# First attention layer: output weights as whole-number codes, scales applied to the products

**Trace summary.** One profiled execution on the slowest core, in us unless ns is written; L12 is line 12 of the kernel. 1 busy time (PEld: TensorE's weight loads), 2 busy tenths in 40 slices (PEclk: granted clock), 3 DMA queues, 4 the chain that ended last, 5 costly groups with the idle time before them and its releaser, 6 DMA issues.

```text
span 417.0 us, 6376 instructions; the slowest of 8 cores (406.9 to 417.0 us)
## 1 busy us (share of the span) xinstructions
PE 376.9 (90%) x1681; PEld 269.7 (65%) x1681; DVE 292.4 (70%) x441; ACT 240.3 (58%) x541; POOL 116.9 (28%) x96
## 2 busy tenths in 40 slices
PE   2899989999999779999699998788899989999996
PEld 1455544555566468788588876666668766787864
DVE  1787466776575998988858878665796358888733
ACT  4012334434675787976768887337384367888630
POOL 1012111100321112022021146744720086674501
PEclk9999999999999998999979999669999899999999
DMA  6999899978796999999999964962346037881000
GB/s 170 323 272 238 219 256 307 249 220 231 247 275 234 284 288 312 358 264 264 306 330 313 295 221 110 355 240 94 110 84 270 2 89 245 274 255 48 0 2 25
DMA packets 28754, 90.49 MB, mean 217 GB/s; under 512 B 4352, under 2 KB 5120, under 8 KB 28720
## 3 DMA queue, kind: packets, MB, share of 16 engines
q1 hardware_dynamic: 28720, 90.09, 70.9%
HBM read 89.81 MB, written 0.26 MB: 216 GB/s over the span
## 4 chain that ended last, share of the span: by engine, by line
PE 57%; DMA 14%; DVE 13%; issue 6%; ACT 4%; SPq 4%; DVEq 0%; POOL 0%; ACTq 0%; POOLq 0%
PE proj_bank L159 9%; DMA weights_raw<-weights_q 7%; DMA weights_raw<-weights_o 7%; PE y_bank L159 6%; PE y_bank L175 5%; DVE weights_split L275 5%; PE proj_bank L164 5%; PE proj_bank L175 4%; PE score_bank L768 4%; PE y_bank L164 4%; PE turn_bank L626 3%; PE probsT_bank L626 3%; PE outT_bank L790 3%; PE outT_bank L782 2%; SPq L583 2%
## 5 line engine op out<-in xcount | busy, mean ns | idle before, releaser
L257 ACT ACTIVATE weights_split<-weights_raw 128x1024 fp32r<-128x1024 f32 x114 | 116.5, 1054 | 30.8 <-DMA weights_raw<-weights_v 10.4
L267 POOL TENSOR_TENSOR weights_split<-weights_raw,weights_split 128x512 fp32r<-128x512 f32 x67 | 94.5, 1433 | 139.6 <-DVE masked_scores L1288 85.8
L275 DVE TENSOR_TENSOR weights_split<-weights_raw,weights_split 128x1024 fp32r<-128x1024 f32 (+1 forms) x89 | 116.4, 1345 | 11.0 <-ACT weights_split L257 9.2
L159 PE MATMUL proj_bank<-weights_split,contextT 128*128 128x512 f32 x160 | 43.9, 415 | 1.7 <-DVE weights_split L275 1.2
L175 PE MATMUL y_bank<-weights_raw,v_step 128*128 128x512 f32 x88 | 43.7, 597 | 0.0
L159 PE MATMUL proj_bank<-weights_split,xT 128*128 128x512 f32 x144 | 39.2, 416 | 2.1 <-DVE v_all L1398 1.0
L159 PE MATMUL y_bank<-weights_split,outT 128*128 128x512 f32 x144 | 37.1, 399 | 0.2 <-ACT outT L992 0.2
L159 PEld LDWEIGHTS proj_bank<-weights_split,contextT 128*128 128x128 f32 x160 | 30.5, 196 | 10.1 <-issue 3.8
L983 ACT ACTIVATE probs<-score_bank,neg_max 128x128 f32<-128x128 f32 x74 | 26.2, 368 | 14.6 <-DVE neg_max L1291 14.5
L159 PEld LDWEIGHTS proj_bank<-weights_split,xT 128*128 128x128 f32 x144 | 26.8, 196 | 8.0 <-issue 3.0
L159 PEld LDWEIGHTS y_bank<-weights_split,outT 128*128 128x128 f32 x144 | 27.1, 191 | 7.2 <-issue 0.7
(11 more groups left out here) (222 smaller groups left out, 656.3 us busy)
## 6 DMA issues: line engine op xcount, KB each, us to landing
weights_raw<-weights_q SPq DMA_DIRECT2D x50, 512.0 KB, 8.5
weights_raw<-weights_o SPq DMA_DIRECT2D x50, 512.0 KB, 6.9
weights_raw<-weights_k SPq DMA_DIRECT2D x24, 512.0 KB, 9.8
weights_raw<-weights_v SPq DMA_DIRECT2D x24, 512.0 KB, 9.6
head_mask<-in_position_bias SPq DMA_DIRECT2D x8, 256.0 KB, 8.7
head_mask<-in_scales SPq DMA_DIRECT2D x6, 256.0 KB, 7.9
kT_step<-in_scales SPq DMA_DIRECT2D x4, 256.0 KB, 9.0
weights_raw<-weights_moe_a SPq DMA_DIRECT2D x2, 512.0 KB, 6.3
```

What stands on the lines that cost most here:

```text
L159: pe.matmul(out, stationary(HI, kt), moving(part, kt), start=first and kt == 0 and part == HI, stop=False, skip_group_check=True)
L257: act.activation(self.split_tiles(n, HI, half * h, half * (h + 1)), self.raw_tiles(n, half * h, half * (h + 1)), ACT.Copy).then_inc(self.h ...
L267: pool.tensor_tensor(self.split_tiles(n, LO, t, t + 1), self.raw_tiles(n, t, t + 1), as_f32(self.split_tiles(n, HI, t, t + 1)), ALU.subtra ...
L275: dve.tensor_tensor(self.split_tiles(n, LO, a, z), self.raw_tiles(n, a, z), as_f32(self.split_tiles(n, HI, a, z)), ALU.subtract).then_inc( ...
```

**Starting point.**

| what | value |
| --- | --- |
| time, median of 2 runs | 425.23 us (422.24 to 428.22) |
| profiled execution, its own time | 418.49 us |
| span of the profiled execution, slowest core | 417.0 us |
| spans of the 8 cores | 406.9 to 417.0 us |
| TensorE matmul busy | 376.9 us (90%) |
| VectorE busy | 292.4 us (70%) |
| ScalarE busy | 240.3 us (58%) |
| GpSimd busy | 116.9 us (28%) |
| hardware DMA queue | 90.09 MB, 70.9% of 16 engines |
| chain that ended last | TensorE 57%, DMA 14%, VectorE 13% |

**Computes.**

```python
def _dequant(codes, scales):
    w = codes.astype(jnp.float32) - 8.0
    return w * jnp.repeat(scales, 128, axis=0)
...
q = hidden_states @ _dequant(q_codes, q_scales)   # k and v alike, 8 kv heads
q, k = _rope(q), _rope(k)
attn = jax.nn.softmax(einsum(q, k) * scale + causal, axis=-1)
out = einsum(attn, v)
return out @ _dequant(o_codes, o_scales)
...
x = x + _L0_attn_ref(_layernorm(x, axis=-1), ...)
```

**Patch.** Seven of the eight output blocks of the first layer are no longer dequantized in place. ScalarE writes code - 8 into a split slot (type fp32r), and the raw slot is free from then on. The attention output is kept as high and low halves, and TensorE multiplies each of its four 128-row parts, both halves, by the codes into a PSUM bank of its own (`part_banks`; `y_bank` serves the first and the fourth part). VectorE multiplies each of the four products by its row of scales, and GpSimd adds the four results to `x`. Of the four scale rows of such a block two are spread by TensorE and copied to SBUF by ScalarE, and two come by DMA; for all other code blocks TensorE spreads all four. The order of conversions on ScalarE and of work on VectorE in a step is changed to suit. The eighth output block stays as before.

```diff
-EARLY_ROWS = [9, 13, 19, 6 * KT]
-
-
-SPREAD_BY_DMA = [r for r in range(EARLY_ROWS[-1], KT * len(CODE_NUMBER)) if r % KT == 2]
-SPREAD_BY_PE = [r for r in range(KT * len(CODE_NUMBER)) if r not in SPREAD_BY_DMA]
-
-
-def rows_until(n):
-
-    if n + 1 < len(EARLY_ROWS):
-        return EARLY_ROWS[n + 1]
-    return KT * len([m for m in CODE_NUMBER if m <= n + BCAST_AHEAD])
+AS_CODES = [NUMBER[SELFATT, "o", s] for s in range(STEPS - 1)]
+
+IN_PLACE = [n for n in CODE_NUMBER if n not in AS_CODES]
+SCALED_TILES = KT * len(AS_CODES)
+EARLY_ROWS = [0, 9, 13, 19, 6 * KT]
+
+
+def rows_of(n):
+    return range(KT * CODE_NUMBER[n], KT * CODE_NUMBER[n] + KT)
+
+
+def rows_during(n):
+
+    if n + 2 < len(EARLY_ROWS):
+        return range(EARLY_ROWS[n + 1], EARLY_ROWS[n + 2])
+    if n in AS_CODES:
+        return rows_of(n)
+    layer, kind, i = ORDER[n]
+    if layer == SELFATT and kind == "q" and i < STEPS - 1:
+        return rows_of(NUMBER[SELFATT, "q", i + 1])
+    if ORDER[n] == (CROSS0, "k", 0):
+        return rows_of(NUMBER[SELFATT, "o", STEPS - 1])
+    return range(0)
+
+
+ROW_ORDER = [r for n in range(-1, CODE_END) for r in rows_during(n)]
+COPIED = KT // 2
+
+SPREAD_BY_DMA = [r for r in ROW_ORDER if CODE_BLOCKS[r // KT] in AS_CODES and r % KT >= COPIED]
+SPREAD_BY_PE = [r for r in ROW_ORDER if r not in SPREAD_BY_DMA]
+assert sorted(ROW_ORDER) == list(range(KT * len(CODE_NUMBER)))
+
+
+def comes_with(r):
+
+    return min(CODE_BLOCKS[r // KT] + 3, CODE_END - 1)
...
+        with nc.sbuf_tensor("scaled_products", [128, SPLIT_SLOTS, 2, BLOCK], F32) as early:
+            self.scaled_products = [early[:, 1, LO, t * TILE:(t + 1) * TILE] for t in range(KT)]
+            self.copied_rows = [early[:, 4, LO, t * TILE:(t + 1) * TILE] for t in range(COPIED)]
...
+                if old in AS_CODES:
+                    sp.wait_ge(self.high_done, 2 * SPLIT_BEFORE[old] + half + 1)
+                elif old in CODE_NUMBER:
                     sp.wait_ge(self.used, old + 1)
...
+            if n in IN_PLACE:
                 continue
...
+            if n in AS_CODES:
+                if n == AS_CODES[0] and h == 0:
+                    act.wait_ge(self.eight_set, 1)
+                act.activation(self.split_tiles(n, HI, half * h, half * (h + 1)),
+                               self.raw_tiles(n, half * h, half * (h + 1)).bitcast(I32), ACT.Identity,
+                               bias=self.minus_eight[:]).then_inc(self.high_done, 1)
+                continue
...
+        part_banks = (y_bank, outT_bank, score0, y_bank)
...
+                if n in AS_CODES:
+                    for r in rows_of(n):
+                        broadcast_row(r)
+                    for h in range(KT):
+                        if h == 0:
+                            pe.wait_ge(outT_high, outs(layer, s))
+                            pe.wait_ge(outT_ready, lows(layer, s))
+                            if s > 0:
+                                pe.wait_ge(stream.scaled, KT * s)
+                        if h % 2 == 0:
+                            stream.wait_codes(pe, n, h // 2)
+                        if h == 2:
+                            between()
+                            pe.wait_ge(exped, at(layer, s + 1))
+                        if h == 3:
+                            pe.wait_ge(stream.scaled, KT * s + 1)
+                        for part in (HI, LO):
+                            done = pe.matmul(part_banks[h], outT[:, part, h * 128:(h + 1) * 128], stream.tile(n, h, HI),
+                                             start=part == HI, stop=part == LO, skip_group_check=True)
+                        done.then_inc(part_done if h < KT - 1 else used, 1)
+                    return
...
                 if layer == SELFATT:
+                    pe.wait_ge(stream.scaled, SCALED_TILES)
+
                     def each_code(h):
                         broadcast_between(n, h)
                         if h == 0:
                             pe.wait_ge(outT_high, outs(layer, s))
                         stream.wait_dequantized(pe, n, h)
                     product_f32(pe, y_bank, lambda h: outT_whole[:, h * 128:(h + 1) * 128],
-                                lambda h: stream.raw_tiles(n, h, h + 1), s == 0, s == STEPS - 1, each_code, between)\
-                        .then_inc(used, 1)
+                                lambda h: stream.raw_tiles(n, h, h + 1), True, True, each_code, between).then_inc(used, 1)
...
+                if layer == SELFATT and s >= 2:
+                    pe.wait_ge(stream.scaled, KT * (s - 2) + 3)
...
+                if layer == SELFATT and s >= 1:
+                    pe.wait_ge(stream.scaled, KT * (s - 1) + 2)
...
+                            if codes:
+                                high(task, hold=3 if s == STEPS - 1 and task[1] == "q" else 1)
+                            elif task != (CROSS0, "q", 1):
                                 high(task)
                     early = layer == CROSS0 and s < 2
+                    if layer == SELFATT and 2 <= s <= STEPS:
+                        copy_rows(s - 2)
                     if 1 <= s <= STEPS and not early:
                         probs_back(layer, s - 1)
+                    if codes:
+                        high((layer, "q", s), hold=int(s == STEPS - 1))
                     if late == [(SELFATT, "v", 1)]:
                         keys_back((SELFATT, "k", 1))
                         read_task(last)
                     if s < STEPS and layer != CROSS1 and not early:
                         queries_back(layer, s)
-                    if 2 <= s < STEPS:
+                    if 2 <= s < STEPS and not codes:
                         high((layer, "o", s - 2), hold=1)
                     if 1 <= s <= STEPS:
                         out_high(layer, s - 1)
-                    if 2 <= s <= STEPS:
-                        high((layer, "o", s - 2))
+                    if 2 <= s <= STEPS and (not codes or s == STEPS - 2):
+                        high((layer, "o", s - 2), hold=int(codes))
+                    if codes and s == STEPS - 1:
+                        high((layer, "q", s))
...
+            def copy_rows(s):
+
+                for r in rows_of(NUMBER[SELFATT, "o", s])[:COPIED]:
+                    if s > 0:
+                        act.wait_ge(stream.scaled, KT * (s - 1) + r % KT + 1)
+                    act.wait_ge(bcast_done, SPREAD_BY_PE.index(r) + 1)
+                    act.activation(stream.copied_rows[r % KT], bcast_bank(r), ACT.Copy).then_inc(stream.row_copied, 1)
...
+            def scale_output(s):
+
+                for h in range(KT):
+                    if s > 0:
+                        dve.wait_ge(x_added, KT * (s - 1) + h + 1)
+                    row = scale_row(rows_of(NUMBER[SELFATT, "o", s])[h])
+                    if h < KT - 1:
+                        dve.wait_ge(part_done, (KT - 1) * s + h + 1)
+                    else:
+                        dve.wait_ge(used, NUMBER[SELFATT, "o", s] + 1)
+                    dve.tensor_tensor(stream.scaled_products[h], part_banks[h], row, ALU.mult).then_inc(stream.scaled, 1)
...
-                dequantize(rows_during(tasks[0])[:2])
-                if 1 <= s <= STEPS:
+                ahead = rows_during(NUMBER[tasks[0]])
+                if s == STEPS:
                     invert(layer, s - 1)
-                dequantize(rows_during(tasks[0])[2:])
+                dequantize(ahead[:2])
+                if 1 <= s < STEPS:
+                    invert(layer, s - 1)
+                dequantize(ahead[2:])
                 if q:
                     rotate(q)
-                dequantize(rows_during(tasks[1])[:2])
+                if 2 <= s <= STEPS:
+                    scale_output(s - 2)
                 low(last, hold=int(s > STEPS))
                 if q:
                     low(q)
-                dequantize(rows_during(tasks[1])[2:])
                 if tasks[1][:2] == (SELFATT, "k"):
                     rotate(tasks[1])
+                if 1 <= s < STEPS:
+                    out_low(layer, s - 1)
...
+            def add_output(s):
+                for h in range(KT):
+                    done = KT * s + h
+                    if done > 0:
+                        pool.wait_ge(x_added, done)
+                    pool.wait_ge(stream.scaled, done + 1)
+                    pool.tensor_tensor(x[:], x[:], stream.scaled_products[h], ALU.add).then_inc(x_added, 1)
...
+                if s >= 2:
+                    add_output(s - 2)
```

More of the change, by code:

```diff
@@ L141 @@
 DVE_LOW_BEFORE = [sum(len(vector_parts(m)) for m in range(n)) for n in range(BLOCKS + 1)]
-SPLIT_BEFORE = [sum(m not in CODE_NUMBER for m in range(n)) for n in range(BLOCKS + 1)]
+SPLIT_BEFORE = [sum(m not in IN_PLACE for m in range(n)) for n in range(BLOCKS + 1)]
 def as_f32(ap):
@@ L205, in __init__ @@
         self.dequantized = sem("tile_dequantized")
+        self.scaled = sem("product_scaled")
+        self.row_copied = sem("scale_row_copied")
```

(68 more changed lines are left out.)

14 lines of the change are left out of this document (5 added, 9 removed).

**Effect.** Run time went up by 3.9%.

The changed kernel took 436.43 us (median of 11 runs, 431.95 to 441.23), the kernel before 426.88 us beside it (10 runs, 419.97 to 429.56). The ratio, 1.0387 with a 95% interval of 1.0302 to 1.0471, is larger than that of these medians (1.022): it leaves out the runs in which a whole die lagged, and so compares about 437 us (434.43 to 437.88) with about 420 us (437 / 1.0387). In every execution of the changed kernel at least one pair of neighbouring cores had a mean granted clock of 0.89 to 0.91, where the others had 0.94 to 0.97. In the profiled one this was cores 0 and 1, which ran at 0.81 from about 175 to 330 us.

What follows compares the result with a forecast made beforehand. TensorE was taken to bound the first layer's steps from 75.69 us on. Gains of 3.0 us (five steps), 1.6 us (product without a query) and 1.5 us (earlier loads) sum to 6 us: 425.2 to about 419 us, range 410 to 428.

Steps and rivals of the forecast that it cites:

- TensorE bounds the steps, and a product gets 1.56 us cheaper: First-layer steps from 75.69 us: TensorE busy all 11.11 us; an output product falls from 3.44 to 1.88 us, in seven steps.
- The query chain takes over beyond 0.58 us a step, 3.0 us in five steps: Query rotation on VectorE, then GpSimd, then TensorE's turning limits each step's gain; five steps at 0.6 us give 3.0 us.
- Another 1.6 us from the product without a query beside it and 1.5 us from earlier loads: Beyond the five steps: 1.6 us from an output product with no query beside it, 1.5 us (estimate) from earlier loads.
- Slots free early, so loads start earlier, 1.5 us: Raw slots free after ScalarE's conversion, so the load the chain waits 10.05 us for starts earlier: 1.5 us, an estimate.
- ScalarE in order holds up the rest, 436 us: Rival: conversions awaiting late loads delay probabilities and queries, 1.5 us a step over seven steps; slower by over 2%: 0.13.
- Later stages just start earlier: Stages after the changed first-layer steps: they only start earlier, with no gain or loss of their own counted.

**Why the prediction was wrong.**

The prediction was 419 us (410 to 428), 6 us less than before; the kernel took 436.43 us against 426.88 us. The main cause is the handover to the second layer, which the prediction counted as a gain: from the rotation of the last queries to the sum in `x` it took 37.6 us instead of 20.7 us, on cores at full clock (those that did not stay at a granted clock of 0.81), against 4.2 us gained in the steps ahead of it. On these cores that makes 11.0 us at the end (422.2 against 411.2 us), with about 1.6 us gained ahead of the steps and behind the handover. About 7 of the 16.9 us are shown to come from the order of GpSimd's queue: with nothing but that order changed the handover took 30.5 us. A run in which the bias rows of the second layer alone were loaded later kept the handover of 37.6 us, had no core that stayed at a granted clock of 0.81, and was slower than the kernel before by 2.64% (1.82 to 3.46%), about 11 us of 420. The changed kernel itself is slower by 3.87% (3.02 to 4.71%); the 5 us more, an estimate, go with the pairs of cores at 0.81 that each of its executions had.

**TensorE bounds the steps, and a product gets 1.56 us cheaper: right.** TensorE's busy time for the output product fell from 4.04 to 2.45 us a step, 1.59 us less (mean of five steps, core 4). A step of 11.1 us went to 10.46 us, TensorE still busy for 10.32 us of it.

**The query chain takes over beyond 0.58 us a step, 3.0 us in five steps: right in size on half of the cores.** The five steps from query block 2 to query block 7 took 52.1 us instead of 56.3, so 4.2 us. On the four cores whose steps were all near 11 us before, the gain was 2.8 us (54.9 to 52.1). The other four gained 5.6 us, since before the change TensorE waited there in two of the steps for code blocks that came late. The chain is there in the trace: in the step of 10.46 us GpSimd's part of the rotation ends at 87.83 us and TensorE turns the queries from 87.97 us. In the steps ahead of it the chain runs through VectorE's dequantization instead, with waits of TensorE of at most 0.7 us.

**Another 1.6 us from the product without a query beside it and 1.5 us from earlier loads: this step failed.** These 3.1 us were placed exactly where the 16.9 us were lost. The sum asked what gets shorter there and not what else each engine has in its queue. GpSimd got four additions of 1.27 us a step, and the prediction counted only its 1.26 us of rotation. Its additions of step 7 stood behind a low half that waited 11.80 us for ScalarE; VectorE then waited 5.14 us for them, and TensorE 3.08 us for VectorE. Before the change GpSimd had a like wait of 8.9 us, and it was free. With the additions put ahead of the low halves, and the low half of the context (an input of the second layer) ahead of the additions, the handover took 30.5 us, 7.1 us less; with the context moved alone 34.5 us; with the high half of the block in question made earlier by ScalarE and GpSimd as it was, 33.2 us; with additions of one column, whose results are then missing from the sum, 30.7 us. So about 7 of the 16.9 us are shown to be the order of GpSimd's queue, some 4 of them the place of the additions. With the queues of GpSimd, ScalarE and VectorE reordered and the bias rows later, no core at 0.81, the kernel was slower than before by 1.02% (0.41 to 1.63%), and by 2.64% with the bias rows later alone: in the time, too, order is 1.6%, about 6.8 us, an estimate. The run with additions of one column shows the other side: their length costs as much as their place, 6.9 us, and whether anything of it is left in a better order was not measured.

**Slots free early, so loads start earlier, 1.5 us: wrong where the prediction placed it.** The load named for it, the second query block of the second layer, went out at 140.10 us instead of 127.16 us (core 7 of either kernel), held in the DMA list behind bias rows that wait until all products are scaled. In the steps the waits for late code blocks are gone, 1.4 us of the mean gain; that the earlier slots did this no run shows. In the handover the next key block went out early, 2.1 us behind the eighth output block in the changed kernel and 0.9 us with all queue orders changed, instead of 3.9 us (core 4), and the two DMAs of that block, which the handover needs first, took 11.5 us (median of two) instead of 5.7 us. Whether the key block or two scale rows that were under way slowed them stays open. With all queue orders changed TensorE still waited 3.9 us there, and the handover stayed at 30.2 us. That and smaller waits stand for the remaining 9.5 us; no run gives their shares.

**ScalarE in order holds up the rest, 436 us: the number came, by another way.** That is luck: no step was stretched by a late conversion, the five steps got shorter. ScalarE's order did matter, but through GpSimd: it made one high half after the key projection of step 8 and not in its idle time ahead of it.

**Later stages just start earlier: right on cores at full clock only.** There the rest took 278.2 us instead of 279.1 us; on the two cores at 0.81 of the profiled execution it took 290 us.

**Waiting costs twice.** In the handover TensorE of core 4 was idle for 10.6 us and also busy 5.2 us longer, with stretches at half clock (128 to 136 us) between those at full clock. The prediction priced all of TensorE's work at full clock.

**What to carry to other kernels.**

Before work is given to an engine that seems idle, look at what its idle time waits for: a wait that is free becomes the wait of everything queued behind it. Price the transition between stages by itself, with the order of each queue there written out, since a gain per step that ends in a longer transition is lost. A slot freed early gives nothing by itself: ask which load the next wait hangs on, what stands ahead of it in the DMA list, and what will be under way beside it.

**What the runs showed of the hardware.**

**GpSimd and VectorE slow each other on some pairs of operations.** While VectorE multiplied a product from PSUM, an addition on GpSimd took its usual 1.26 us; while VectorE subtracted two tiles of SBUF, 1.72 and 2.00 us. VectorE's subtraction of 128x512 elements took 0.68 us at 131.11 us with GpSimd idle and 1.78 us at 132.84 us beside it (changed kernel, core 4):

```profile
126.05 1.26 POOL L1691 TENSOR_TENSOR x_stream<-x_stream,scaled_products 128x512 f32<-128x512 f32 x1 [0.20 <-POOL x_stream L1691]
...
131.11 5.73 DVE L315 TENSOR_TENSOR weights_split<-weights_raw,weights_split 128x512 fp32r<-128x512 f32 x4
...
134.03 1.72 POOL L1691 TENSOR_TENSOR x_stream<-x_stream,scaled_products 128x512 f32<-128x512 f32 x1
135.96 2.00 POOL L1691 TENSOR_TENSOR x_stream<-x_stream,scaled_products 128x512 f32<-128x512 f32 x1 [0.20 <-POOL x_stream L1691]
```

The Trainium skill, "GPSIMD Engine Reference", section "Specifications", says that GpSimd shares its SBUF interfaces with VectorE and that contention arises with VectorE instructions that have two SBUF inputs, among others. By that, the trace agrees: the multiplication has one input in PSUM, the subtraction two in SBUF.

**TensorE's clock fell to half after waits in the handover.** Windows of 4 us of the changed kernel, core 4, columns as in the rows of before; TensorE was busy for 1.07 us of the 4 us ahead of the first, and ran at 0.50 (1.2 GHz) in both, with all of the second busy:

```profile
128.00:132.00 4.00, 2.23 (x4) 0.59 (x3) 2.43 (x5) 1.36 (x2) 2.06 (x2) 0.50 0.00 0
132.00:136.00 4.00, 4.00 (x10) 3.13 (x11) 4.00 (x3) 3.01 (x4) 3.48 (x3) 0.50 0.63 164
```

**A level of 0.81 came to pairs of cores.** The first row below is core 0 of the changed kernel, the second core 4 in the same stretch, with TensorE busy throughout on both:

```profile
190.00:200.00 10.00, 10.00 (x44) 8.49 (x43) 9.79 (x13) 7.69 (x10) 0.15 (x1) 0.81 0.77 228
```

```profile
190.00:200.00 10.00, 10.00 (x57) 8.55 (x56) 9.79 (x13) 8.77 (x13) 0.00 (x0) 1.00 0.87 251
```

Cores 0 and 1 had it in this execution and cores 2 to 7 did not. By the mean clock of whole executions (a pair of cores at 0.91 or less) it came in all 28 executions of the changed kernel and of the three that keep both the place of the bias rows and the full additions, and in two of the four with additions of one column; in the 8 executions of the two kernels whose bias rows come later in the DMA list no core was below 0.94. What brings it on stays open. The Trainium skill, "TensorE: Matmul & The Clock Gate", section "Seeing it yourself", tells of a peak-current limit that sets a whole die to 13/16 of the clock. The level agrees with the 0.81 here; the extent does not, since here it took two cores of a die and left the other two at full clock, and the measurement decides.
